# Layer 0 in split single passes, 18 of 32 banks on ScalarE's route, and VectorE tile by tile

**Profile.** How to read it: one execution, slowest core, us unless ns; L and a number is a source line. 1 busy time by engine, 2 the same in 40 slices (tenths; PEclk the granted TensorE clock), 3 DMA queues, 4 the chain that set the end, 5 groups by cost and what they waited for, 6 DMA issues and landing times.

```text
span 987.6 us, 13025 instructions
## 1 busy us (share of the span) xinstructions
PE 870.8 (88%) x3444; PEld 643.7 (65%) x3444; DVE 770.9 (78%) x2506; ACT 646.2 (65%) x2174; POOL 503.3 (51%) x460
## 2 busy tenths in 40 slices
PE   0328999999999999999999999999999999999967
PEld 0115777776777777776777777776777777777743
DVE  0112789888888888988888888888888888888892
ACT  1208667677767777777776777767777677776712
POOL 6774665655565656565555556544444343444320
PEclk9998999999999999999999999999999999999998
DMA  9046756656666565656766666556566666663420
GB/s 254 12 143 167 159 136 135 127 140 158 164 156 150 138 152 133 140 126 149 167 141 152 150 142 149 137 137 128 149 155 144 145 153 139 143 144 74 86 43 0
DMA packets 53100, 133.75 MB, mean 135 GB/s; under 512 B 8273, under 2 KB 21809, under 8 KB 48834
## 3 DMA queue, kind: packets, MB, share of 16 engines
q0 software_dynamic: 22528, 69.22, 39.0%
q1 hardware_dynamic: 27570, 59.94, 17.9%
q10 hardware_dynamic: 2928, 3.76, 1.3%
HBM read 62.64 MB, written 5.24 MB: 69 GB/s over the span
## 4 chain that ended last, share of the span: by engine, by line
PE 64%; DVE 24%; POOL 6%; issue 3%; DMA 2%; ACT 1%; SPq 0%; POOLq 0%
DVE acc L509 13%; PE acc L584 10%; PE yd L566 9%; PE yd L568 9%; PE yd L567 9%; PE ya L566 8%; PE ya L567 8%; PE ya L568 8%; POOL emb L259 5%; DVE yd L518 5%; DVE prev_lo L480 2%; DVE yd L509 2%; DMA x<-xt_scratch 2%; DVE sum L491 2%; DVE sum L524 1%
## 5 line engine op out<-in xcount | busy, mean ns | idle before, releaser
L405 ACT ACTIVATE scaled<-ya,emb 128x128 f32<-128x128 f32 x2048 | 584.1, 370 | 235.5 <-PE ya L568 233.2
L509 DVE SCALAR_TENSOR_TENSOR acc<-yd,emb,acc 128x128 f32<-128x128 f32 x1792 | 485.1, 343 | 103.8 <-PE yd L568 103.8
L276 POOL DMA_DIRECT2D scaled<-scaled x128 | 114.9, 898 | 347.0 <-ACT scaled L405 330.4
L566 PE MATMUL yd<-w_hi,prev_hi 128*128 128x512 f32 x512 | 240.8, 470 | 44.8 <-DVE sum L524 43.3
L285 POOL TENSOR_TENSOR part<-scaled 128x512 f32<-128x512 f32 x128 | 193.7, 1514 | 53.6 <-DMA scaled<-scaled 43.6
L566 PE MATMUL ya<-w_hi,prev_hi 128*128 128x512 f32 x512 | 202.4, 395 | 4.8 <-ACT scaled L405 3.0
L567 PE MATMUL yd<-w_lo,prev_hi 128*128 128x512 f32 x512 | 200.7, 392 | 0.0
L567 PE MATMUL ya<-w_lo,prev_hi 128*128 128x512 f32 x512 | 200.6, 392 | 0.0
L568 PE MATMUL yd<-w_hi,prev_lo 128*128 128x512 f32 x512 | 200.5, 392 | 0.0
L568 PE MATMUL ya<-w_hi,prev_lo 128*128 128x512 f32 x512 | 200.4, 391 | 0.0
L566 PEld LDWEIGHTS yd<-w_hi,prev_hi 128*128 128x128 f32 x512 | 96.1, 188 | 104.4 <-DVE sum L524 63.7
(11 more groups left out here) (52 smaller groups left out, 370.9 us busy)
## 6 DMA issues: line engine op xcount, KB each, us to landing
scaled<-scaled POOLq DMA_DIRECT2D x128, 512.0 KB, 5.8
xb<-xt_scratch SPq DMA_DIRECT2D x32, 1024.0 KB, 7.7
x<-xt_scratch SPq DMA_DIRECT2D x64, 192.0 KB
xm<-xt_scratch SPq DMA_DIRECT2D x32, 256.0 KB, 10.3
emb<-in_tbl,idx POOLq DMA_INDIRECT x128, 3.8
scaled<-in_L_rec_filter SPq DMA_DIRECT2D x8, 256.0 KB, 6.8
xt_scratch<-xt_stage SPq DMA_DIRECT2D x7, 256.0 KB, 4.7
xt_scratch<-xt_stage SPq DMA_DIRECT2D x9, 128.0 KB, 5.1
```

The source lines that it names most:

```text
L276: pool.dma_start(piece[:, 0:AB * C // 2], piece[:, AB * C // 2:AB * C], accum_op=ALU.add).then_inc(halved[n % PR], 16)
L405: op = act.activation(scaled[:, tile % PR, C * j + N * i:C * j + N * (i + 1)], ya[:, n % RA, N * i:N * (i + 1)], ACT.Copy, scale=scale_of( ...
L509: dve.scalar_tensor_tensor(after, y_part, scale_of(c, q, HB * j + i), before, ALU.mult, ALU.add).then_inc(chained, 1)
L566: pe.matmul(dst, v_hi, m_hi, start=start, stop=False)
```

**Starting point.**

| what | before |
|---|---|
| time, median of 3 runs | 989.13 us (988.8 to 994.21) |
| profiled execution: time, and span of the records | 989.43 us, 987.6 us |
| busy TensorE matmuls, weight loads | 870.8 us (88%), 643.7 us (65%) |
| busy VectorE | 770.9 us (78%), 2,506 instructions |
| busy ScalarE | 646.2 us (65%), 2,174 instructions |
| busy GpSimd | 503.3 us (51%), 460 instructions |
| granted TensorE clock, mean over the core | 0.991 |

**Computes.**

```
e  = stack([tbl_f[ids[:, f]] for f in range(32)], axis=1)      # (512, 32, 32): sample, field, d
z0 = einsum('bhd,bmd->bhmd', e, e).reshape(512, 32*32, 32)
cur0 = relu(einsum('bpd,pn->bnd', z0, filter_0[0]))            # (512, 128, 32)
z1 = einsum('bhd,bmd->bhmd', e, cur0).reshape(512, 32*128, 32)
cur1 = relu(einsum('bpd,pn->bnd', z1, filter_1[0]))            # (512, 128, 32)
z  = concatenate([cur0, cur1], axis=1).sum(-1)                 # (512, 256)
h  = relu(concatenate([z, dense_ctx], axis=1) @ W_top1 + b_top1)
h  = relu(h @ W_top2 + b_top2)
y  = h @ W_top3
```

**Change tried.** Layer 0's products go into a PSUM bank, `prod`. ScalarE rounds each to a high part in fp32r (`split_high`), VectorE subtracts it to get the low part (`split_low`), and TensorE runs three fp32r passes for each product where it ran one fp32 matmul; the filter is split likewise once at the start. The bank comes from `yd`, which has three slots. Of the eight banks of a tile, four or five (18 of 32 a chunk) go to ScalarE, the DMA and GpSimd; three or four to VectorE. GpSimd adds a fifth bank with an instruction of its own and folds to two partial sums instead of four (`sum_up`). VectorE takes one tile at a time, in two chains that begin with the two partial sums and are joined by one addition; it follows ScalarE's tiles by three. `sum0` has two buffers, the `xb` load comes in two halves, and the smaller steps of a chunk have new places.

The core of the diff; the functions that were removed are those printed above.

```diff
-    DB = 4
-    AB = F // HB - DB
-    A_FIELD = HB * DB
-    RD, RA = 4, 2
+    DQ = (4, 3, 4, 3)
+    AQ = tuple(F // HB - n for n in DQ)
+    A_CHUNK, D_CHUNK = sum(AQ), sum(DQ)
+    LAG = 3
+    RD, RA = 3, 2
...
         acc0 = psum("acc0", [P, C])
+        prod = psum("prod", [P, C])
         xm_ps = psum("xm_ps", [P, C])
         yd = psum("yd", [P, RD, C])
...
-        whole = sb("whole", [P, 2, C])
+        hi = sb("hi", [P, 2, C], F32R)
+        lo = sb("lo", [P, 2, C], F32R)
...
-        scaled = sb("scaled", [P, PR, AB * C])
...
-        part = sb("part", [P, 2, DC, HB, N])
-        acc = sb("acc", [P, 2, N])
...
+        scaled = sb("scaled", [P, PR, max(AQ) * C])
...
+        quarter = sb("quarter", [P, 2, C])
+        part = sb("part", [P, PR, 2, N])
+        acc = sb("acc", [P, 2, 2, N])
...
-        sum0 = sb("sum0", [P, C])
-        sum1 = sb("sum1", [P, BT, 2, N])
+        sum0 = sb("sum0", [P, 2, C])
...
+            def halve(tile):
+                pool.wait_ge(a_used, a_number(tile // DC, tile % DC, 3) + 1)
+                piece = scaled[:, tile % PR, :]
+                pool.dma_start(piece[:, 0:2 * C], piece[:, 2 * C:4 * C], accum_op=ALU.add).then_inc(halved[tile % PR], 16)
+
+            def sum_up(tile):
+                piece, four = scaled[:, tile % PR, :], quarter[:, tile % 2, :]
+                if tile > 1:
+                    pool.wait_ge(part_ready, tile - 1)
+                pool.wait_ge(halved[tile % PR], 16 * (tile // PR + 1))
+                pool.tensor_tensor(four, piece[:, 0:C], piece[:, C:2 * C], ALU.add).then_inc(quartered, 1)
+                pool.wait_ge(quartered, quarters(tile) + 1)
+                if AQ[tile % DC] == 5:
+                    pool.wait_ge(a_used, a_number(tile // DC, tile % DC, 4) + 1)
+                    pool.tensor_tensor(four, four, piece[:, 4 * C:5 * C], ALU.add).then_inc(quartered, 1)
+                    pool.wait_ge(quartered, quarters(tile) + 2)
+                if tile >= PR:
+                    pool.wait_ge(chained, chain_base(tile - PR) + 2)
+                pool.tensor_tensor(part[:, tile % PR].rearrange("p i n -> p (i n)"), four[:, 0:2 * N], four[:, 2 * N:4 * N],
                                    ALU.add).then_inc(part_ready, 1)
...
+            def split_high(c, k):
+                n = KT * c + k
+                act.wait_ge(product_ready, n + 1)
+                if n > 1:
+                    act.wait_ge(split_used, n - 1)
+                act.activation(hi[:, n % 2, :], prod[:], ACT.Copy).then_inc(hi_ready, 1)
...
+                for q in range(DC):
+                    if turning and q == 1:
                         bt = (c + TURN_LEAD) // CPB
                         act.wait_ge(gathered[bt], 16 * F)
                         sort_d(bt, slice(0, F))
+                        stage_xt(bt, 0)
+                        stage_xt(bt, 1)
+                    for j in range(AQ[q]):
+                        scale_bank(c, q, j)
+                        if c + 1 < CHUNKS:
+                            if (q, j) == (0, 2):
+                                split_high(c + 1, 1)
+                            if (q, j) == (1, 1):
+                                split_high(c + 1, 2)
+                            if (q, j) == (1, 3):
+                                split_high(c + 1, 3)
+                            if (q, j) == (2, 3):
+                                prev_high(c + 1)
+                        if c + 2 < CHUNKS:
+                            if (q, j) == (2, 0):
+                                copy_xm(c + 2)
+                            if (q, j) == (3, 2):
+                                small_high(c + 2)
+                            if (q, j) == (3, 4):
+                                split_high(c + 2, 0)
...
+            def split_low(c, k):
+                n = KT * c + k
+                dve.wait_ge(hi_ready, n + 1)
+                dve.tensor_tensor(lo[:, n % 2, :], prod[:], hi[:, n % 2, :].bitcast(F32), ALU.subtract).then_inc(lo_ready, 1)
...
+            def add_bank(tile, j):
+                n, base, last = d_number(tile, j), chain_base(tile), DQ[tile % DC] - 1
+                dve.wait_ge(d_ready, n + 1)
                 if j == 0:
+                    dve.wait_ge(part_ready, tile + 1)
+                    if tile > 1:
+                        dve.wait_ge(chained, chain_base(tile - 1))
                 for i in range(HB):
+                    y_part, chain = yd[:, n % RD, N * i:N * (i + 1)], acc[:, tile % 2, i % 2, :]
+                    before = part[:, tile % PR, i, :] if (j == 0 and i < 2) else chain
+                    after = y_part if (j, i) == (last, HB - 1) else chain
+                    if j > 0 or i > 1:
+                        dve.wait_ge(chained, base + HB * j + i - 1)
+                    dve.scalar_tensor_tensor(after, y_part, scale_of(tile, HB * j + i), before,
+                                             ALU.mult, ALU.add).then_inc(chained, 1)
+
+            def end_of_chains(tile):
+                last = DQ[tile % DC] - 1
+                return yd[:, d_number(tile, last) % RD, N * (HB - 1):N * HB]
+
+            def join_chains(tile):
+                total = end_of_chains(tile)
+                dve.wait_ge(chained, chain_base(tile + 1) - 1)
+                dve.tensor_tensor(total, total, acc[:, tile % 2, 0, :], ALU.add).then_inc(chained, 1)
+
+            def add_to_sum1(tile):
+                bt = tile // (DC * CPB)
+                dve.wait_ge(chained, chain_base(tile + 1))
+                if tile % (DC * CPB) == 0:
+                    dve.tensor_scalar(pooled1_b[:, bt, :], end_of_chains(tile), 0.0, None, ALU.max).then_inc(summed1, 1)
                 else:
+                    dve.wait_ge(summed1, tile)
+                    dve.scalar_tensor_tensor(pooled1_b[:, bt, :], end_of_chains(tile), 0.0, pooled1_b[:, bt, :],
+                                             ALU.max, ALU.add).then_inc(summed1, 1)
...
             for c in range(CHUNKS + 1):
+                for q in range(DC):
+                    tile = DC * c + q - LAG
+                    if tile >= TILES:
+                        break
+                    for j in range(DQ[tile % DC]):
+                        if tile >= 0:
+                            add_bank(tile, j)
+                            if j == DQ[tile % DC] - 1:
+                                join_chains(tile)
+                        if c + 1 < CHUNKS:
+                            if (q, j) == (0, 0):
+                                split_low(c + 1, 0)
+                                product(c + 1, 1)
+                            if (q, j) == (0, 2):
+                                split_low(c + 1, 1)
+                                product(c + 1, 2)
+                            if (q, j) == (1, 1):
+                                split_low(c + 1, 2)
+                                product(c + 1, 3)
+                            if (q, j) == (1, 3):
+                                split_low(c + 1, 3)
+                            if (q, j) == (3, 0):
+                                prev_low(c + 1)
+                            if (q, j) == (3, 1):
+                                add_to_sum0(c + 1)
+                        if c + 2 < CHUNKS and (q, j) == (3, 2):
+                            product(c + 2, 0)
+                        if tile >= 0 and j == DQ[tile % DC] - 1:
+                            add_to_sum1(tile)
...
+                pe.wait_ge(lo_ready, n + 1)
+                three_passes(acc0[:], w0_hi[:, k, :], w0_lo[:, k, :], hi[:, n % 2, :], lo[:, n % 2, :],
+                             k == 0, False).then_inc(split_used, 1)
...
+            def bank(dst, c, q, fields):
+                cols = slice(P * q, P * (q + 1))
+                return three_passes(dst, prev_hi[:, c % 3, cols], prev_lo[:, c % 3, cols], w1_hi[:, fields, :],
+                                    w1_lo[:, fields, :], True, True)
+
             def bank_a(c, q, j):
+                n, first = a_number(c, q, j), HB * (DQ[q] + j)
                 pe.wait_ge(a_used, n - RA + 1)
+                bank(ya[:, n % RA, :], c, q, slice(first, first + HB)).then_inc(a_ready, 1)
+
+            def bank_d(tile, j):
+                n = d_number(tile, j)
+                if n >= RD:
+                    before, k = D_BANKS[n - RD]
+                    if k == DQ[before % DC] - 1:
+                        pe.wait_ge(summed1, before + 1)
+                    else:
+                        pe.wait_ge(chained, chain_base(before) + HB * (k + 1))
+                bank(yd[:, n % RD, :], tile // DC, tile % DC, slice(HB * j, HB * (j + 1))).then_inc(d_ready, 1)
...
+                for q in range(DC):
+                    tile = DC * c + q - LAG
+                    if tile >= TILES:
+                        break
+                    if turning and q == 1:
                         bt = (c + TURN_LEAD) // CPB
                         pe.wait_ge(sorted_d, 2 + bt)
                         turn_x(bt, 0)
```

(176 more changed lines are left out.)

83 lines of the change are left out of this document (20 added, 63 removed).

**Outcome.** The kernel now needs 3.7% less time.

The changed kernel took 953.69 us (median of 4 runs, 951.76 to 953.91) beside 988.96 us for the kernel before (988.28 to 994.21): a ratio of 0.9628, 95% interval 0.9593 to 0.9663, 35 us less. The profiled execution spans 951.8 us. First the page of the changed kernel: busy time of each engine, the chain that ended last, and the first four lines of its costliest groups.

The account below looks back on a forecast made before the run. ScalarE was to bound the kernel, VectorE close behind, at 26.4 us a chunk: 0.95 us x 32 = 30 us less, with some 5 us more at the start offset at the end, giving 958 us, range 928 to 988.

Parts of the forecast that it names:

- The step on TensorE: Layer 0 on TensorE: three passes for one fp32 matmul take 4 x 0.18 us off a chunk, leaving 24.7 us.
- ScalarE becomes the engine that limits, with VectorE close behind: Steady chunks: ScalarE needs 25.0 us, nearer 26 with gaps, VectorE 24 to 25.5, against TensorE's 24.7.
- the copies and the gaps: ScalarE's chunk: four more copies, seven at 0.61 us each; a gap at each bank brings 25.0 us nearer 26.
- the forecast's own terms: VectorE: loses eight multiply-adds (0.27 us) and three additions per pair, gains four subtractions (0.68 us) and joins: 24 to 25.5 us.
- The stalls: TensorE's waits in a chunk before the change: 1.9 us beyond its own work, 1.4 us of them at a pair's end.
- The end of a pair: TensorE's wait on L524, 1.4 us a chunk: removed, as a tile's slots come free bank by bank.
- The forecast of 26.4 us a chunk: Time of a steady chunk after the change, from about 27.35 us before: 0.95 us x 32 = 30 us less.
- The start: Before the steady chunks: gets some 5 us longer by the split of the first four products.
- the end: After the last chunks: as much shorter as the start gets longer, since VectorE follows by three tiles instead of four.
- The way to slower: Three engines wait in turn over few slots; 1.9 us stalls stay: 27.9 us a chunk, 1,006 us; chance of slower 0.10.

**Why the prediction was right in its time and wrong about what limits.**

The forecast was 958 us, in a range of 928 to 988; the kernel took 953.69 us, 0.9628 of the 988.96 us before (0.9593 to 0.9663).

**The main cause.** TensorE is what limits the changed kernel, and its layer 0 got shorter, which is worth about 22 of the 35 us. One fp32 matmul of 128x512 occupied it for 0.86 us, three fp32r passes for 3 x 0.227 = 0.68 us. With the fp32 matmul put back into the changed kernel, and the splitting of products taken out, it took 975.84 us, 22 us more, though ScalarE and VectorE had less to do; a chunk took 27.07 us in place of 26.34 (means of 30 full chunks). With one of the three passes taken out of it, it took 925.05 us, 28.6 us less. That gain had to be made possible: the split put into the old kernel by itself gave 1,012.48 us, 2.0% slower, as VectorE's busy share rose from 87% to 93% in the middle of the run and it came to lead the chain that ended last, with 61% of the span. The multiply-adds and additions that VectorE lost pay for the subtractions: with fp32 put back into the changed kernel it was busy for 156 of 200 us, against 174 before the change, and with the split for 176. The rest of the change without the split gained 1.6%: of its span, 8.2 us in the chunks (27.07 us each, 27.35 before) and 9.4 at the end, less 3.7 at the start. Which part of it makes the room for the split, the two banks a chunk that moved or the order tile by tile, no run separates. On fp32 in itself, the Trainium skill, FP8 and Floating Point Precision, TensorE Precision Notes, says that true fp32 takes four passes through the array; the trace comes near it, since 0.86 us is 3.8 of the passes that lie 0.227 us apart.

**The step on TensorE was right.** It was to lose 4 x 0.18 us a chunk. By passes 0.227 us apart (six in a row take 1.36 us), a chunk held 97 passes and four fp32 matmuls, 97 x 0.227 + 4 x 0.86 = 25.46 us, and now holds 109 passes, 24.74 us: 0.72 us less.

**"ScalarE becomes the engine that limits, with VectorE close behind" was wrong.** ScalarE was put at 25 to 26 us a chunk, VectorE at 24 to 25.5. Both were busy for 176 of the 200 us from 400 to 600, 23.2 us of a chunk of 26.34. For ScalarE the banks were sized nearly right: the 72 multiplies of a chunk kept it busy for 72 x 0.281 = 20.2 us (152.4 us for 543 of them), where 18 x 1.15 = 20.7 were forecast. The mis-sized terms are the copies and the gaps. A copy was taken at its duration, 0.61 us, but neighbours overlap. Around one copy of the changed kernel, ScalarE's timeline reads

```profile
501.81 1.60 ACT L439 ACTIVATE scaled<-ya,emb 128x128 f32<-128x128 f32 x5
503.29 0.62 ACT L419 ACTIVATE hi<-prod 128x512 fp32r<-128x512 f32 x1
503.76 3.45 ACT L439 ACTIVATE scaled<-ya,emb 128x128 f32<-128x128 f32 x12
```

The copy of 0.62 us takes 0.47 us from start to start; 3.0 us of a chunk's 23.2 are left for seven copies and the sorting, 0.4 us each, where 4.3 us were forecast. And three banks in a row take 3.45 us, with no gap between them: a gap at a bank, 1 us of the forecast, is a wait for TensorE and no work of ScalarE. With its copies of the high part cut to a quarter, the kernel took 951.87 us, no difference that counts: ScalarE had slack.

For VectorE the forecast's own terms don't give 24 to 25.5 us. The lines of 400 to 600 us of its additions, two of the kernel before and two of the changed one:

```profile
L518 DVE TENSOR_TENSOR yd<-yd,part 128x256 f32<-128x256 f32 x44 | 19.0, 431 | 1.3
L524 DVE SCALAR_TENSOR_TENSOR sum<-yd,sum 128x256 f32<-128x256 f32 x14 | 5.9, 424 | 0.5
...
L578 DVE TENSOR_TENSOR yd<-yd,acc 128x128 f32<-128x128 f32 x31 | 9.3, 300 | 1.1
L587 DVE SCALAR_TENSOR_TENSOR pooled_b<-yd,pooled_b 128x128 f32<-128x128 f32 x30 | 8.6, 287 | 0.5
```

Before, it was busy for 23.8 us of a chunk (174 of 200 us). Eight multiply-adds (2.2 us), six additions (2.6 us) and two sums (0.8 us) go; four subtractions (2.7 us), four joins (1.2 us) and four sums (1.1 us) come: some 23 us, as measured.

**The stalls were in part replaced, and the sum came out by luck.** The end of a pair, 43.3 us of waiting by TensorE in all, shrank to 1.5 us at the ends of tiles, as forecast. But a chunk without a transpose takes 25.80 us and still holds 25.80 - 24.74 = 1.06 us beyond the passes, against 27.16 - 25.46 = 1.70 before. They lie now in front of ya banks: with 18 of them a chunk in two slots, some follow each other without enough between them, and the weight load waits for ScalarE to empty the slot, 122 times (12 before). One such bank began 0.03 us late and its next pass came 0.34 us after it instead of 0.23, so 0.14 us was lost; at that price, an estimate from one place, the 122 cost some 17 us in all. In three chunks TensorE also transposes the embeddings of the next samples, and these places add 0.53 us to the mean of 26.34 (0.19 before), for which the forecast had no term. The forecast of 26.4 us a chunk met the measured 26.34 by luck: it took ScalarE's 26 us for the limit, where it is 24.74 us of passes, 1.06 of stalls and 0.53 at the transposes.

**The start came out in size but not for its reason, and the end was too small.** The second chunk's copy of the high part came 5.1 us later (93.8 to 98.9), where the split of the first four products was to cost some 5 us. But with fp32 put back it still came at 97.5: only 1.4 us are the split's, and 3.7 us come with the rest of the change, from a cause that is open. The end was to give as much back and gave 10.7 us. From ScalarE's last bank to VectorE's last sum the kernel before took 22.4 us (942.8 to 965.2), as eight banks of each of the last two pairs were added up after each other; the changed one takes 12.5 us (918.2 to 930.7), with three tiles left and three or four banks in each. The split has no part in it: with fp32 put back the time after the last high part was 64.0 us, near the 62.7 of the change and not the 73.4 before.

**The way to slower did not come.** Three engines of 25 to 26 us that wait in turn were to give 1,006 us. Two of the three had 23.2 us of work in 26.34, a slack of some 3 us each. That this slack took up the waits for the shallow buffers is argued; no run varied the buffers.

**What to carry to other kernels.**

A cheaper form of a step on the engine that limits only pays if the engines that prepare its operands have room: here the same split was worth 22 us after the work had been moved and cost 21 us before. Take an engine's load from starts to starts of neighbouring instructions, not from durations times counts, before you call it the next limit. After one wait is removed, count what is left beyond the limiting engine's own work: here a part of it moved to the next ring of buffers. And take a chunk's time from full chunks alone: here the first interval is 19.5 us, a full chunk without a transpose 25.80.

**What the hardware showed beyond that.**

Three times in the execution, TensorE transposes the embeddings of the next 128 samples, and in the changed kernel it waited 2.2 us for ScalarE's sorting before it. The timeline of TensorE there:

```profile
427.55 1.09 PE L660 MATMUL ya<-identity,emb_sorted 128*128 128x128 f32 x8 [2.18 <-ACT emb_sorted L397]
428.89 0.61 PE L651 MATMUL ya<-w_hi,prev_hi 128*128 128x512 f32 x1 [0.25 <-ACT xt_stage L406]
429.30 0.63 PE L652 MATMUL ya<-w_lo,prev_hi 128*128 128x512 f32 x1
429.73 0.63 PE L653 MATMUL ya<-w_hi,prev_lo 128*128 128x512 f32 x1
```

and the stretches around it (us; busy us of PE, PEld, DVE, ACT, POOL; granted clock, DMA share, GB/s):

```profile
426.00:428.50 2.50, 0.95 (x8) 0.86 (x8) 1.59 (x4) 1.75 (x5) 1.82 (x3) 1.00 0.57 189
428.50:432.20 3.70, 3.45 (x10) 2.62 (x9) 0.53 (x2) 1.97 (x6) 3.39 (x4) 0.59 0.72 168
```

After the wait and eight short transposes, passes lie 0.43 us apart instead of 0.23, and the granted clock averages 0.59: the lower level, 1.2 GHz in place of 2.4, for most of the stretch. The kernel before waited 0.6 us at its transposes and stayed at 1.00. A chunk with a transpose takes 31.08 us in the changed kernel and 25.80 without, so the three places cost 15.8 us together, waiting and clock; in the kernel before they cost 5.7 us (29.06 and 27.16). The change thus lost 10 us here, which the forecast did not have.

The wait does not always bring the clock down. In the changed kernel with ScalarE's copies cut to a quarter, the first of the three places reads (TensorE's timeline, then the stretch behind it)

```profile
216.20 1.09 PE L661 MATMUL ya<-identity,emb_sorted 128*128 128x128 f32 x8 [2.18 <-ACT emb_sorted L397]
...
217.50:221.20 3.70, 3.65 (x16) 3.02 (x17) 1.71 (x7) 2.89 (x10) 3.34 (x4) 1.00 0.68 154
```

with the same wait and a granted clock of 1.00. That chunk took 29.47 us, the other two of that kernel, after which the clock fell, 30.97 and 30.96: 1.5 us is what the clock costs at a place, and the other 3.7 us of the 5.2 come with the wait. With the fp32 matmul put back, the first place kept its clock too: 30.24 us against 31.51 and 31.84. Of twelve such places in the changed kernel and the three made from it, the clock fell at ten. The Trainium skill, TensorE: Matmul & The Clock Gate, Loop structure matters more than you think, says that a loop with a long DMA wait between its matmuls runs them cold; the trace agrees at those ten places, with one wait of 2.2 us, for ScalarE.

In the changed kernel, a pass behind a weight load that had to wait comes 0.34 us after the one ahead instead of 0.23 (509.31 to 509.65 in TensorE's timeline): a wait of 0.03 us in the matmuls costs 0.14 us in all.
